# Attention units: probabilities turned one unit later, three score-side chunks in a row, values ahead of the output projection

**Profile.** One profiled execution on the slowest core, in us unless ns is written; L12 is line 12 of the kernel. 1 busy time (PEld: TensorE's weight loads), 2 busy tenths in 40 slices (PEclk: granted clock), 3 DMA queues, 4 the chain that ended last, 5 costly groups with the idle time before them and its releaser, 6 DMA issues.

```text
span 863.1 us, 19140 instructions
## 1 busy us (share of the span) xinstructions
PE 730.5 (85%) x6974; PEld 487.7 (57%) x6974; DVE 658.9 (76%) x1263; ACT 508.9 (59%) x1521; POOL 379.3 (44%) x427
## 2 busy tenths in 40 slices
PE   3698789788696995587889998999999769999996
PEld 1255455456473764244656565656566547777775
DVE  5979799678889847779998988898888993543443
ACT  4499675545368464477677777686866632432221
POOL 1944363344445355566654556545655561000000
PEclk9899999988797768798999999999999889999999
DMA  6021111510483500214300000000003000000000
GB/s 206 13 63 19 34 19 35 71 23 11 97 278 74 148 1 1 98 51 164 137 1 2 2 0 0 0 1 0 1 1 105 2 0 2 7 14 7 6 7 13
DMA packets 59271, 36.98 MB, mean 43 GB/s; under 512 B 41184, under 2 KB 50240, under 8 KB 59200
## 3 DMA queue, kind: packets, MB, share of 16 engines
q1 hardware_dynamic: 59200, 36.03, 15.1%
HBM read 30.99 MB, written 5.03 MB: 42 GB/s over the span
## 4 chain that ended last, share of the span: by engine, by line
PE 29%; DVE 12%; ACT 6%; POOL 6%; issue 5%; DVEq 0%; POOLq 0%; ACTq 0%
POOL rq L2241 4%; DVE qn L2328 3%; PE ptb L1954 3%; PE ptb L2041 3%; PE scb L2041 2%; ACT sq L2099 2%; PE scb L1924 2%; PE pjC L1913 2%; PE pjA L2016 2%; PE pjC L2016 2%; PE pjB L1899 2%; PE vb L2016 2%; PE pjB L2016 2%; PE pjA L1899 2%; PE pjC L1899 1%
## 5 line engine op out<-in xcount | busy, mean ns | idle before, releaser
L2241 POOL TENSOR_TENSOR rq<-rq,mhalf 128x4 f32<-128x4 f32 x96 | 102.6, 1069 | 7.5
L1210 POOL TENSOR_TENSOR acc<-acc,far 128x488 f32<-128x488 f32 x54 | 57.9, 1075 | 99.0 <-DVE acc L1361 99.0
L1361 DVE SCALAR_TENSOR_TENSOR acc<-ring,cw,acc 128x504 f32<-128x504 f32 x108 | 79.1, 734 | 19.2 <-ACT far L999 17.7
L719 PE MATMUL ring<-region 128*128 128x512 f16 (+1 forms) x156 | 52.8, 354 | 23.4 <-DVE acc L1361 11.2
L2240 POOL TENSOR_TENSOR rq<-ms,epsw 128x4 f32<-128x4 f32 x96 | 28.7, 299 | 98.7 <-ACT sq L2099 98.2
L998 ACT ACTIVATE acc<-ring,cw 128x512 f32<-128x512 f32 x54 | 36.9, 683 | 54.2 <-PE ring L721 53.4
L2289 POOL TENSOR_TENSOR gs_xq<-gs_xq,spare 128x1 f32<-128x1 f32 x8 | 1.5, 190 | 125.4 <-DVE gs_xq L2492 125.4
L720 PE MATMUL ring<-region 128*128 128x512 f16 (+1 forms) x156 | 53.1, 354 | 0.0
L721 PE MATMUL ring<-region 128*128 128x512 f16 (+1 forms) x156 | 52.9, 353 | 0.0
L2113 ACT ACTIVATE qT<-pjA,prm 128x512 f32<-128x512 f32 x32 | 24.9, 777 | 42.5 <-PE pjA L1913 42.2
L2473 DVE SCALAR_TENSOR_TENSOR region<-pjC,gs_xq 128x176 f32<-128x176 f32 (+1 forms) x40 | 16.0, 433 | 39.6 <-ACT gs_xq L2196 38.9
(11 more groups left out here) (345 smaller groups left out, 2268.9 us busy)
## 6 DMA issues: line engine op xcount, KB each, us to landing
region<-in_w SPq DMA_DIRECT2D x8, 512.0 KB, 4.5
region<-in_wproj SPq DMA_DIRECT2D x8, 512.0 KB, 5.8
region<-in_wu SPq DMA_DIRECT2D x4, 704.0 KB, 6.4
gs_xq<-in_w SPq DMA_DIRECT2D x4, 640.0 KB, 5.1
kq<-in_w SPq DMA_DIRECT2D x4, 512.0 KB, 7.6
region<-in_wd SPq DMA_DIRECT2D x4, 512.0 KB, 5.6
ud_dram<-region SPq DMA_DIRECT2D x48, 32.0 KB, 1.7
Ue<-ud_dram SPq DMA_DIRECT2D x3, 512.0 KB, 3.3
```

Source lines behind the costliest of these rows:

```text
L719: pe.matmul(out, stat_h, mov_h, start=start, stop=False)
L1210: pool.tensor_tensor(a[:, :, 3:], a[:, :, 3:], f[:, :, 0:T - 3], ALU.add).then_inc(summed, 1)
L1361: i = v.scalar_tensor_tensor(dst, src, cw[:, c, 3 - tap:4 - tap], dst, ALU.mult, ALU.add)
L2241: pool.tensor_tensor(rq[:, c], rq[:, c], mhalf[:], ALU.pow).then_inc(rq_done.sem, 1)
```

**Starting point.**

| | before |
|---|---|
| median of 3 runs | 866.04 us |
| the profiled execution | 864.85 us, span 863.1 us |
| TensorE busy | 730.5 us (85%) |
| VectorE busy | 658.9 us (76%) |
| ScalarE busy | 508.9 us (59%) |
| GpSimd busy | 379.3 us (44%) |
| granted TensorE clock, mean | 0.933 |

**Computes.**

```python
q = ln(fp8_linear(ln_out, wq) ); k = ln(fp8_linear(ln_out, wk)); v = fp8_linear(ln_out, wv)
core = softmax(q @ k.T / sqrt(128)) @ v            # 16 query heads, 8 key heads, per sequence
qx = ln(fp8_linear(ln_out, wqx)); kx, vx = split(ctx @ w_kv_x.T); kx = ln(kx)
xout = softmax(qx @ kx.T / sqrt(128)) @ vx
catq = fp8(clip(concat([core, xout]) / proj_smooth, -448, 448))
x = layernorm(x + catq @ wproj.T * scale)          # then the mixture of experts
```

**Modification.** TensorE turns the probabilities of a unit (`turn_p`) behind the scores of the next unit, and no longer behind the turns of its own step; ScalarE's copy of them (`copy_p`) moves with it, to between the first and the second group of squares. TensorE makes the values ahead of the projection. VectorE scales all three chunks before it sums the exponentials, and quantises the values before it takes the projection's result. The first quantised unit of a tile waits for a new signal that comes after the eighth matmul of the projection, and no longer for the last. At the end of the part, the copies for the last two units and the first conversion of the down weights change their order.

```diff
--- before.py
+++ after.py
@@ -1745,6 +1745,7 @@
         wp_ready, mv_done, rs_done, yt_done = (sig("wp_ready", 1), sig("mv2_done", 1), sig("rs2_done", 1),
                                                         sig("yt_done", 1))
         x_done = sem("x2_done")
+        cat_used = sig("cat_used", 1)
 
         wu = cut.region[:, 0:NC3 * ew.size].bitcast(F16).rearrange("p (c l k n) -> p c l k n", c=NC3, l=2, k=KT)
         at = NC3 * ew.size
@@ -1925,11 +1926,11 @@
                                               kT[:, q, g, s], start=True, stop=True)
                     i.then_inc(sc_ready.sem, 1)
 
-                def turn_p(n, te):
+                def turn_p(n):
                     p_done.wait(pe, n, 1)
                     pt_used.wait(pe, n.before(), 1)
-                    if te is not None:
-                        yt_done.wait(pe, te, 1)
+                    if n.off % UN == 1:
+                        yt_done.wait(pe, Tile(n.off // UN - 1, n.reg, 1), 1)
                     for g in range(4):
                         i = pe.transpose(ptb[:, g * P:(g + 1) * P], sc[:, n.parity, g * P:(g + 1) * P], ident[:])
                     i.then_inc(pt_ready.sem, 1)
@@ -1952,6 +1953,8 @@
                         pe.wait_ge(cut.high_done, len(cut.order))
                     for h in range(NH2):
                         i = pe.matmul(ptb[:, 0:D], cat[:, h, :], wp[:, h, :], start=h == 0, stop=h == NH2 - 1)
+                        if h == NH2 // UN - 1:
+                            i.then_inc(cat_used.sem, 1)
                     i.then_inc(wp_ready.sem, 1)
 
                 def ahead(n):
@@ -1964,20 +1967,20 @@
                 def unit(l, n, m, te):
                     if n is not None:
                         scores(n)
+                    if l is not None:
+                        turn_p(l)
                     if m is not None:
                         chunk(m, 1)
                         chunk(m, 2)
                         chunk(m, 3)
+                    if l is not None:
+                        values(l)
                     if te is not None:
                         project(te, l)
-                    if l is not None:
-                        values(l)
                     if m is not None:
                         turn(m, 0)
                         turn(m, 1)
                         turn(m, 2)
-                    if n is not None:
-                        turn_p(n, te)
                     if m is not None and (m.reg is not None or m.off + 1 < UN * NT):
                         chunk(m.after(), 0)
 
@@ -2045,6 +2048,7 @@
                 scores(LAST)
                 for t in range(NT - 1):
                     x_turn(t)
+                turn_p(LAST.before())
                 values(LAST.before())
                 pe.wait_ge(s_xl, 4)
                 pe.wait_ge(s_wr, 2)
@@ -2057,7 +2061,7 @@
                         if t is not None:
                             up(t, c)
                         if first and (t.off, c) == (0, 0):
-                            turn_p(LAST, None)
+                            turn_p(LAST)
                         if first and (t.off, c) == (0, 3):
                             values(LAST)
                         if first and (t.off, c) == (2, 0):
@@ -2128,6 +2132,9 @@
                 def unit(l, n, m, te):
                     if m is not None:
                         mean_square(m, 0)
+                    if l is not None:
+                        copy_p(l)
+                    if m is not None:
                         mean_square(m, 1)
                         mean_square(m, 2)
                     if n is not None:
@@ -2139,8 +2146,6 @@
                         affine(m, 1)
                         affine(m, 2)
                         copy_v(m)
-                    if n is not None:
-                        copy_p(n)
 
                 def copy_p(n):
                     pt_ready.wait(act, n, 1)
@@ -2177,9 +2182,10 @@
                     act.activation(pr[:, t], pr[:, t], ACT.Exp).then_inc(s_e, 1)
                     act.activation(ze[:, t], lg[:, t, E], ACT.Exp, scale=-1.0).then_inc(s_ze, 1)
 
-                down_high(0)
                 x_high(0)
                 x_high(1)
+                copy_p(LAST.before())
+                down_high(0)
                 sub_done.wait(act, LAST, 1)
                 act.activation(sc[:, LAST.parity], sc[:, LAST.parity], ACT.Exp, scale=QSCALE).then_inc(exp_done.sem, 1)
                 x_high(2)
@@ -2354,7 +2360,7 @@
                     pv_ready.wait(v, l, 1)
                     u = l.off % UN
                     if u == 0:
-                        wp_ready.wait(v, Tile(l.off // UN - 1, l.reg, 1), 1)
+                        cat_used.wait(v, Tile(l.off // UN - 1, l.reg, 1), 1)
                     for b in range(2):
                         i = v.tensor_tensor(cat[:, 8 * u:8 * u + 8, b * T:(b + 1) * T],
                                             pv[b][:].rearrange("p (h s) -> p h s", s=T),
@@ -2369,15 +2375,13 @@
                     if m is not None:
                         scale(m, 0)
                         scale(m, 1)
+                        scale(m, 2)
                     if n is not None:
                         inv_sum(n)
-                    if m is not None:
-                        scale(m, 2)
-                    if te is not None:
-                        tile_sums(te)
                     if l is not None:
                         quant_values(l)
                     if te is not None:
+                        tile_sums(te)
                         tile_out(te)
                     up_low(n)
```

**Estimate beforehand.** TensorE almost bounds the attention, with about 2.5 us idle a tile; 1.2 us less a tile over eight tiles gives 866.0 - 9.6 + 0.9, about 857.3 us, range 849 to 866.

**Outcome.** New time over old: 0.9959, so close to no change.

The changed kernel takes 863.05 us (median of 20 runs, 860.97 to 867.62), beside 866.62 us (863.82 to 871.07) for the kernel before in the same runs: ratio 0.9959, 95% interval 0.9944 to 0.9973. That is 3.6 us faster, where 8.7 us had been forecast.

The account below looks back on a forecast made before the run.

Parts of the forecast that it names:

- the rearranged end: At the end of the attention part: reordered copies and weight conversion give back up to 1 us, entered as +0.9 us.
- The third scaling ahead of the sum: On VectorE in attention units: scaling no longer waits behind the sum of exponentials, saving 0.3 to 0.4 us a unit.
- The turn of the probabilities behind the scores: On TensorE: the 0.46 us turn leaves the place before the next scores, so scores start earlier but not the next chunk.
- The values ahead of the projection: Ahead of the 3.49 us projection on TensorE: lets VectorE quantise during the projection, where it idled; no separate size.
- ScalarE's copy of the probabilities: On ScalarE: the 0.60 us copy leaves the place before the first squares and should fit into the second chunk's wait.
- the tile's deviation: In the projection's unit: VectorE waits about 1 us more for this value, a cost against the gain.
- VectorE as the new bound: Attention tiles: VectorE's work and waits exceed 40 us, a tile 0.5 us longer, about 870 us; chance of slower 0.10.

**Why the forecast had the direction and missed the size.**

The forecast was 857.3 us, 1.2 us less for each of eight attention tiles and up to 1 us more at the rearranged end. The kernel took 863.05 us, 3.6 us less than before. The time fell within the range given, but the sum behind it was wrong in both parts: a tile gained 0.27 us, and the rearranged end gained where a loss had been counted. That the direction came out as forecast is mostly luck, as 1.7 of the 2.0 us that the traces place in the changed code come from a move that the forecast had no price for.

**Main cause of the measured gain: one line moved behind the attention.** ScalarE converts the first down weights behind the first two conversions of x instead of ahead of them, which releases GpSimd's conversions of 2.1 to 3.1 us each later. With this move alone in the kernel before, the time was 862.58 us beside 866.93 us (ratio 0.9943, 0.9917 to 0.9968), with attention tiles unchanged at 39.5 us. The whole change with only this move undone took 864.36 us beside 866.93 us (0.9996, 0.9964 to 1.0028), which is not resolved from the kernel before. The stretch from the last scores to the second expert tile was 31.9 and 30.2 us before and after the change, 29.3 us with the single move, and 32.2 us with it undone. Over all eight traces it was 31.9 to 32.2 us in the three kernels with the old order and 29.3 to 30.3 us in the five with the new one. In that stretch VectorE does the same work in 28.9, 27.3, 26.4 and 30.4 us (before, after, move alone, move undone). The forecast had counted the rearranged end as a loss of up to 1 us and had no term for what the late conversion releases. The rest of the rearranged end does cost about that: 0.3 us in the stretch with the old order (32.2 beside 31.9 us) and 0.9 us with the new one (30.2 beside 29.3 us). The move of the conversion, worth 2.1 to 2.6 us, was the missing term. The Trainium skill's page "SBUF — State Buffer", section "Who interferes with whom", says that a VectorE instruction with two inputs from SBUF contends with a GpSimd instruction that reads SBUF. The traces agree: a 128x1024 addition of two such inputs took 2.50 us beside a GpSimd subtraction of 2.17 us, and 0.69 us elsewhere.

**The third scaling ahead of the sum helped, but in two units of four. This is the first step that failed.** The forecast took 0.3 to 0.4 us for every unit, and its 1.2 us a tile is four times the lower of these. With the sum of the exponentials put back between the second and the third scaling, a tile of the changed kernel went from 39.27 to 39.84 us, so the order is worth 0.57 us a tile. It came in two steps of four only (8.79 for 9.02 us and 8.88 for 9.21 us). In the projection's step and the one behind it the third turn waits at most 0.1 us for the third scaling in the changed kernel, with either order: the cross attention's longer chunks, and in the first of them the 3.5 us projection, fill the time. The forecast also multiplied by eight tiles. The first nine steps, which hold weight setup, took 100.92 and 100.99 us, so that only the 22 steps behind them could show a tile's gain.

**The turn of the probabilities behind the scores was held to cost nothing. This is the second step that failed.** Its 0.46 us left the place between the third turn and the next scores, and the forecast counted an earlier start of the scores and no price for the new place ahead of the next chunk. In the projection's step the scores do not start earlier. They need the turned keys, which ScalarE copies in 0.78 us after its copies of the queries, and TensorE could turn probabilities and make chunk 0 in the meantime. In the projection's step before the change:

```profile
511.98 0.60 PE L1913 MATMUL pjC<-identity,qn 128*128 128x128 f32 x4
512.41 0.60 PE L1934 MATMUL ptb<-identity,sc 128*128 128x128 f32 x4
512.85 1.03 PE L1899 MATMUL pjA<-region,gs_xq 128*128 128x512 f16 x4
513.91 1.15 PE L1924 MATMUL scb<-kT,qT 128*64 128x64 f32 x32
```

and after it:

```profile
513.12 0.60 PE L1914 MATMUL pjC<-identity,qn 128*128 128x128 f32 x4
513.71 1.04 PE L1900 MATMUL pjA<-region,gs_xq 128*128 128x512 f16 x4
515.05 1.15 PE L1925 MATMUL scb<-kT,qT 128*64 128x64 f32 x32 [0.30 <-ACT kT L2117]
516.13 0.66 PE L1935 MATMUL ptb<-identity,sc 128*128 128x128 f32 x4
```

From the third turn to the scores it is 1.93 us both times: the turn had stood in the shadow of ScalarE's copies, and without it TensorE idles 0.30 us there. Behind the scores it pushes the next chunk by 0.49 us (from 516.13 to 516.62 us). The projection's step went from 12.09 to 12.53 us, and the last step from 8.61 to 9.07 us. In the 3rd and 4th step the scores do start 0.3 to 0.4 us sooner behind the third turn (1.60 and 1.53 us for 1.91 and 1.90 us), but that is less than the 0.49 us behind them, so that the next chunk comes 0.1 to 0.2 us later. With the sum put back, so that only the moved turn and the moved values are left, a tile took 39.84 us beside 39.54 us: the move costs 0.30 us a tile. With the turn between chunk 1 and chunk 2 a tile took 38.85 us, 0.42 us less than in the changed kernel.

**The move was needed all the same.** With the third scaling ahead of the sum and the turn left where it was, the kernel took 899.6 us in a single run, and TensorE waited 1.3 us in a step for the probabilities.

**The values ahead of the projection gave nothing in steady tiles.** The forecast named them as a help for VectorE. With them behind the projection again, and the quantisation behind the projection's sums, a tile took 39.31 us beside 39.27 us. VectorE was not what the step waited for: in the changed kernel it gets to the quantisation only at 510.4 us, behind the third scaling and the sum, and the projection ends 1.8 us later.

The account of a tile is then 39.54 - 0.57 + 0.30 = 39.27 us, where 38.3 us was forecast. Over the last 22 steps of the attention the gain is 0.27 us, as the last two of them lose 0.9 us of the 1.2 us that five tiles had gained. Two smaller readings of the forecast held: ScalarE's copy of the probabilities fits in while it waits for the second chunk (it still waits 0.27 us behind the copy), and VectorE waits 0.94 us for the tile's deviation, where about 1 us had been said. The rival that was named, VectorE as the new bound, did not come about: its busy time is 34.5 us a tile as before.

What stays open: the profiled executions before and after differ by 2.7 us, and of these the steady steps and the stretch behind the attention explain 2.0 us. The rest is for the most part 0.9 us more in the untouched first part and 1.7 us less at the end of the last expert tile; both places differ by as much between traces of other kernels that have the same code there. The medians differ by 0.9 us more than the profiled executions, and nothing here places that. The whole times do not settle the share of the move either: the interval with the move undone overlaps that of the whole change, and the kernel with the values put back, which keeps the move and has a stretch of 30.3 us, has the same ratio of 0.9995 (0.9965 to 1.0024). So that the move by itself makes the kernel faster is shown by the whole times, but its share in the 3.6 us rests on the stretches.

**What to carry to other kernels.**

An instruction moved off one place of an in-order engine is only a gain if that engine was the last to be ready there: look for what the next instruction waits on with it gone, here ScalarE's copy, before counting its time, and price the place to which it goes. A change in one engine's order that lengthens another result's latency (the sum behind the scaling) has to be paired with a later consumer, and the two have to be priced as a pair. When a change touches the end of a stage too, measure that stretch by itself, since one moved line there outweighed a rewritten loop.

**What the runs showed of the hardware beyond that.**

The same VectorE instruction can take two to four times as long beside GpSimd: 0.43 and 1.23 us (one input, 128x1024 bf16), 0.69 and 2.50 us (two inputs, 128x1024 bf16). A small one grows far more: an operation on 128x56 elements with two inputs took 2.03 us where it began 0.2 us behind a GpSimd subtraction of 2.17 us, and 0.22 us elsewhere. When the conversion by ScalarE was moved, GpSimd's work began 2.0 to 3.5 us later behind the last scores. That changed which instructions were hit, and with that the stretch by 2.1 to 2.6 us.

The last expert tile has two lengths. From its last up matmuls to the end it took 22.3 to 22.5 us in the kernel before and three of the experiments' kernels, and 20.8 us in the changed kernel and three others, with either order at the entry in both groups. The busy time by stretches in the kernel before and in the changed one (columns as in the result's section; the granted clock stands behind the five busy times):

```profile
850.00:854.00 4.00, 4.00 (x23) 3.19 (x24) 0.49 (x1) 0.47 (x1) 0.00 (x0) 0.59 0.11 37
```

```profile
848.00:852.00 4.00, 3.06 (x28) 2.80 (x29) 1.95 (x4) 0.60 (x1) 0.00 (x0) 1.00 0.11 37
```

TensorE had idled 1.86 and 1.87 us just before its work at 849.95 and 848.94 us. In one case the granted clock then averaged 0.59 over 4 us, close to its lower level of 1.2 GHz for most of that time, and in the other it stayed at 2.4 GHz. The other six traces go the same way: in the long tiles the clock averaged 0.58 to 0.64 over 4 us behind that wait, in the short ones 1.00. A difference of 1.7 us between two single traces of this program can be no more than this.

The untouched first part of the program ended between 355.35 and 365.68 us in the eight traces, so that whole times of this kernel resolve differences under 0.3% only with many runs, while steady steps repeat to 0.05 us between traces with the same order.
